# Storing the transposed normalised features in the front and loading them in the edge turns

## What was changed

In the front, SyncE stores each of the 32 transposed groups (`featT`, 128 x 512 float32, 256 KB) to a new tensor in memory, and ScalarE writes a `featT` buffer again only when the store from it has landed. In the edge turns the normalising, the transposes and the copy are gone: ScalarE issues a load of the unit's stored group at the start of a turn. The hidden chunks of the *next* unit are made in a turn, behind that turn's two exponents and ahead of the gates' exponent; those of the first unit are made ahead of the loop. TensorE makes the results of one expert and then the next unit's two hidden chunks of that expert, so that `hid` can stay single.

```diff
@@ -358,12 +358,14 @@
         self.normed, self.turned, self.featT_s, self.projected, self.kept = (
             sem(f"{tag}_{n}") for n in ("normed", "turned", "featT", "projected", "kept"))
         self.x, self.rstd, self.shift, self.ident, self.weight, self.cols, self.into = x, rstd, shift, ident, weight, cols, into
+        self.stored = [sem(f"{tag}_stored{u}") for u in (0, 1)]
 
     def act_step(self, act, n, u):
             a, f = n + 1, n + 2
             if live(a):
                 act.wait_ge(self.turned, a + 1)
                 ge(act, self.projected, a - 1)
+                ge(act, self.stored[a % 2], 16 * (a // 2))
                 act.activation(self.featT[:, (u + 1) % 2, :, :], self.b_featT[(u + 1) % 2][:, :, :], ACT.Copy).then_inc(self.featT_s, 1)
             if live(f):
                 ge(act, self.turned, f - 1)
...
@@ -384,13 +386,17 @@
                     last = pe.matmul(self.b_out[u % 2][:, v, 0:self.cols], self.featT[:, u % 2, v, :], self.weight, start=True, stop=True)
                 last.then_inc(self.projected, 1)
 
+    def sp_store(self, sp, n, to):
+        sp.wait_ge(self.featT_s, n + 1)
+        sp.dma_start(to[n], self.featT[:, n % 2, :, :].rearrange("p v i -> p (v i)")).then_inc(self.stored[n % 2], 16)
+
     def dve(self, dve, n):
         dve.wait_ge(self.projected, n + 1)
         dve.tensor_scalar(self.into[:, n * PER:(n + 1) * PER, :], self.b_out[n % 2][:, :, 0:self.cols], 1.0, None, ALU.mult).then_inc(self.kept, 1)
...
@@ -888,21 +894,32 @@
+            stored = [0]
+
+            def store(upto):
+                while stored[0] < upto:
+                    gat.sp_store(sp, stored[0], feats_dram)
+                    stored[0] += 1
+
             for n in range(GROUPS):
                 ge(sp, added, n - 1)
                 sp.dma_start(got[:, n % 2, :, :], tokens_v[:, n * PER:(n + 1) * PER, :]).then_inc(came[n % 2], 16)
                 if n == 1:
                     sp.wait_ge(sorted_s, 1)
                     sp.dma_start(keys_dram.rearrange("(p b) f -> p (b f)", p=P), from_to["sorted"][0][:, :]).then_inc(keys_out, 16)
+                store(n - 27)
             sp.wait_ge(ids_s, 1)
             sp.dma_start(ids_dram[0:P, :], from_to["sorted"][1][:, :].bitcast(U32)).then_inc(ids_out, 16)
             sp.wait_ge(ids_out, 16)
             sp.wait_ge(cleared, clears(edges_dram) * 16 + 16)
             table_v = table_dram.rearrange("(b i) c -> i b c", i=NODES)
             for c in range(GROUPS // CHUNK):
+                store(min((c + 1) * CHUNK + 1, GROUPS))
                 cols = slice(c * CHUNK * PER, (c + 1) * CHUNK * PER)
                 sp.wait_ge(gat.kept, (c + 1) * CHUNK)
                 sp.dma_start(table_v[:, cols, :], tab[:, cols, :]).then_inc(tabled, 16)
+            for u in (0, 1):
+                sp.wait_ge(gat.stored[u], 16 * (GROUPS // 2))
             sp.wait_ge(tabled, 16 * (GROUPS // CHUNK))
 
         @block.tensor
...
@@ -1205,11 +1222,11 @@
 
-        feat, featT = sb("x1_feat", [P, UNIT, FEAT]), sb("x1_featT", [P, SPAN])
+        featT = sb("x1_featT", [P, SPAN])
         hid, weighed, y = sb("x1_hid", [P, E * HC1, SPAN]), sb("x1_weighed", [P, UNIT, FEAT]), sb("x1_y", [P, UNIT, FEAT])
 
-        b_next, b_featT, b_hid, b_res = ps("b_next", [P, 512]), ps("x1_b_featT", [P, UNIT, P]), ps("x1_b_hid", [P, 2, SPAN]), ps("x1_b_res", [P, E, UNIT, FEAT])
-        b_most, b_due, b_plan = b_featT[:, 0, :], b_hid[:, 0, 0:UNITS], b_res[:, 0, :, :]
+        b_next, b_first, b_hid, b_res = ps("b_next", [P, 512]), ps("b_first", [P, P]), ps("x1_b_hid", [P, 2, SPAN]), ps("x1_b_res", [P, E, UNIT, FEAT])
+        b_most, b_due, b_plan = b_first[:, :], b_hid[:, 0, 0:UNITS], b_res[:, 0, :, :]
 
         consts_in, weights_in, drawn = (sem(f"p_{n}") for n in ("consts_in", "weights_in", "drawn"))
         prepared, shifted, spread, turned_plan, planned, init_exp = (sem(f"p_{n}") for n in (
...
@@ -1468,7 +1485,6 @@
                 step(dve.tensor_tensor(one[:, :, :], one[:, :, :], per4(first[:, :]), ALU.mult))
 
                 take(dve, res_mm, 1)
-                dve.sem_inc(hid_free, 1)
 
                 settle()
                 for e in range(E):
...
@@ -1587,38 +1603,38 @@
                 take(act, summed, 1)
                 act.dma_start(out[:, bass.ds(unit * UNIT, UNIT), :], y[:, :, :]).then_inc(out_done, 16)
 
-            def turn(mine, before):
-                for v in range(UNIT):
-                    b = mine * UNIT + v
-                    last = act.activation(feat[:, v, :], x[:, bass.ds(b, 1), :].rearrange("p o f -> p (o f)"), ACT.Identity,
-                                          bias=shift[:, bass.ds(b, 1)], scale=rstd[:, bass.ds(b, 1)])
-                last.then_inc(normed, 1)
-                take(act, turned, 1)
-                act.activation(featT[:, :], b_featT[:, :, :].rearrange("p v i -> p (v i)"), ACT.Copy).then_inc(featT_s, 1)
-                take(act, hid_free, 1)
+            def fetch(unit):
+                act.dma_start(featT[:, :], feats_dram[bass.ds(unit, 1)].rearrange("o p f -> p (o f)")).then_inc(featT_in, 16)
+
+            def hidden():
                 for c in range(E * HC1):
                     act.wait_ge(hid_mm, c + 1)
                     act.activation(hid[:, c, :], b_hid[:, c % 2, :], ACT.Gelu, bias=b1[:, c:c + 1]).then_inc(hid_s, 1)
                 act.sem_inc(hid_mm, -E * HC1)
+
+            def turn(before, after):
+                fetch(after)
                 send(before)
                 take(act, scored, 1)
                 act.activation(sc[:, :, :, :], sc[:, :, :, :], ACT.Exp).then_inc(exped, 1)
                 act.activation(fade[:, :, :], fade[:, :, :], ACT.Exp).then_inc(exped, 1)
+                hidden()
                 take(act, gap_s, 1)
                 act.activation(w_taken[:, :, :], w_taken[:, :, :], ACT.Exp, scale=1.0 / HEADS).then_inc(gap_exped, 1)
 
             act.wait_ge(planned, 1)
             more, rest, late = bounds(act)
+            fetch(planned_unit(act, 1))
+            hidden()
             with act.Fori(0, more) as t:
-                turn(planned_unit(act, t + 1), planned_unit(act, t))
+                turn(planned_unit(act, t), planned_unit(act, t + 2))
             with act.Fori(0, late) as m:
-                turn((m + UNITS - rest) & (UNITS - 1), (m + 2 * UNITS - 1 - rest) & (UNITS - 1))
+                turn((m + 2 * UNITS - 1 - rest) & (UNITS - 1), (m + UNITS + 1 - rest) & (UNITS - 1))
             send(UNITS - 1)
             act.wait_ge(out_done, 16)
 
         @block.tensor
         def _(pe):
-            pe.sem_inc(hid_free, 1)
             pe.sem_inc(res_free, 1)
             pe.wait_ge(drawn, 4)
...
@@ -1635,26 +1651,34 @@
             last.then_inc(turned_plan, 1)
             pe.wait_ge(weights_in, 64)
 
-            def turn():
-                take(pe, normed, 1)
-                for v in range(UNIT):
-                    last = pe.transpose(b_featT[:, v, :], feat[:, v, :], ident)
-                last.then_inc(turned, 1)
-                take(pe, featT_s, 1)
-                for c in range(E * HC1):
+            def hidden(chunks):
+                for c in chunks:
                     if c >= 2:
                         pe.wait_ge(hid_s, c - 1)
                     pe.matmul(b_hid[:, c % 2, :], w1[:, c // HC1, c % HC1 * P:(c % HC1 + 1) * P], featT[:, :], start=True, stop=True).then_inc(hid_mm, 1)
-                take(pe, res_free, 1)
-                take(pe, hid_s, E * HC1)
-                for e in range(E):
+
+            def results(experts):
+                for e in experts:
                     pe.matmul(b_res[:, e, :, :], ones[0:1, :], b2[0:1, e, :].unsqueeze(1).to_broadcast([1, UNIT, FEAT]), start=True, stop=False)
                     for v in range(UNIT):
                         for c in range(HC1):
                             last = pe.matmul(b_res[:, e, v, :], hid[:, e * HC1 + c, v * P:(v + 1) * P], w2[:, e * HC1 + c, :], start=False,
                                              stop=(v == UNIT - 1 and c == HC1 - 1))
-                last.then_inc(res_mm, 1)
-
+                return last
+
+            def turn():
+                take(pe, res_free, 1)
+                take(pe, hid_s, E * HC1)
+                for e in range(E):
+                    last = results((e,))
+                    if e == E - 1:
+                        last.then_inc(res_mm, 1)
+                    if e == 0:
+                        take(pe, featT_in, 16)
+                    hidden(range(e * HC1, (e + 1) * HC1))
+
+            take(pe, featT_in, 16)
+            hidden(range(E * HC1))
             pe.wait_ge(planned, 1)
             more, rest, late = bounds(pe)
             with pe.Fori(0, more):
...
@@ -1667,6 +1691,7 @@
     keys_dram = nc.dram_tensor("keys", (EDGES // FAN, FAN), F32).ap()
     slots_dram = nc.dram_tensor("slots", (EXPERTS * CAPACITY, SLOT), F32).ap()
     rows_dram = nc.dram_tensor("token_results", (TOKENS, FEAT), F32).ap()
```

(13 more changed lines are left out.)

## What the kernel has to compute

```python
x = x + _L1_ffn_ref(_layernorm(x, axis=-1), ...)
# inside it, x is the normalised input, M = 16384 nodes
h = (x_flat @ W_gat).reshape(M, HEADS, NUM_EXPERTS)
e = leaky_relu(a_src[src] + a_dst[dst])
ee = exp(e - segment_max(e, dst)[dst])
alpha = ee / (segment_sum(ee, dst)[dst] + 1e-16)
agg = segment_sum(h[src] * alpha[:, :, None], dst) + b_gat
scores = _layernorm(agg, ln_gamma, ln_beta).reshape(M, HEADS, NUM_EXPERTS).mean(1)
topk_s, topk_i = top_k(scores, 2); w = softmax(topk_s)
for ei in range(NUM_EXPERTS):
    g = where(topk_i == ei, w, 0).sum(-1)
    hh = gelu(x @ W1[ei] + b1[ei], approximate=False)
    out = out + g[..., None] * (hh @ W2[ei] + b2[ei])
```

## Where the time went without the edit

| what | value |
| --- | --- |
| median of 3 runs | 3105.24 us |
| the profiled execution's own time, and its span | 3105.39 us, 3103.0 us |
| busy: TensorE, VectorE, ScalarE, GpSimd | 1785.4, 2253.1, 1204.0, 1841.8 us |
| L1519, the gathers of table rows on GpSimd | 1024 of them, 995.5 us busy, 972 ns each |
| L1601, the Gelus on ScalarE | 256 of them, 175.9 us busy, 687 ns each |
| L1605, the exponents' table loads on ScalarE | 32 of them, 41.1 us busy, 1283 ns each |

### Its profile

One profiled execution on the slowest core, in us unless ns is written; L12 is line 12 of the kernel. 1 busy time (PEld: TensorE's weight loads), 2 busy tenths in 40 slices (PEclk: granted clock), 3 DMA queues, 4 the chain that ended last, 5 costly groups with the idle time before them and its releaser, 6 DMA issues. The chain is left out here.

```text
span 3103.0 us, 31205 instructions
## 1 busy us (share of the span) xinstructions
PE 1785.4 (58%) x8789; PEld 1237.0 (40%) x8829; DVE 2253.1 (73%) x4422; ACT 1204.0 (39%) x2447; POOL 1841.8 (59%) x1723
## 2 busy tenths in 40 slices
PE   0676664318788878366873254554455545555455
PEld 0555553215555555255772132332223323333233
DVE  7999978698999999887744366555655556555566
ACT  2676774414444444165861122222222222222222
POOL 4600024773445544365676777777777777777771
PEclk9898885559999999587966577777777777777777
DMA  5697000100111110222112212222122221222211
GB/s 213 212 357 289 4 19 23 42 30 28 38 42 40 48 43 11 85 65 67 29 37 42 39 31 42 44 42 42 33 42 44 42 40 35 42 44 42 38 37 35
DMA packets 170130, 192.35 MB, mean 62 GB/s; under 512 B 59241, under 2 KB 126096, under 8 KB 169008
## 3 DMA queue, kind: packets, MB, share of 16 engines
q1 hardware_dynamic: 107616, 118.69, 11.6%
q0 software_dynamic: 57088, 62.48, 10.6%
q10 hardware_dynamic: 5328, 9.97, 0.9%
HBM read 91.70 MB, written 105.25 MB: 63 GB/s over the span
## 5 line engine op out<-in xcount | busy, mean ns | idle before, releaser
L1519 POOL DMA_INDIRECT edge_rows<-node_table,edge_ids x1024 | 995.5, 972 | 313.1 <-issue 298.7
L1146 POOL DMA_INDIRECT token_results<-arena,token_of x160 | 249.8, 1561 | 300.6 <-ACT arena L1082 220.8
L583 DVE TENSOR_TENSOR sort_ping<-sort_pong 128x1024 f32<-128x1024 f32 (+1 forms) x232 | 395.2, 1745 | 12.6 <-ACT sort_pong L1016 8.0
L1139 POOL DMA_INDIRECT slots<-arena,send x128 | 175.8, 1373 | 372.9 <-ACT arena L1038 337.5
L583 DVE TENSOR_TENSOR sort_pong<-sort_ping 128x1024 f32<-128x1024 f32 (+1 forms) x230 | 390.0, 1737 | 8.6 <-ACT sort_ping L1016 3.6
L1641 PE MATMUL x_b_featT<-ident,x_feat 128*128 128x128 f32 x128 | 34.8, 427 | 624.8 <-PEq L1243 624.8
L1391 DVE TENSOR_TENSOR win_score<-win,masked 128x320 f32<-128x320 f32 x64 | 28.7, 490 | 446.4 <-DMA win<-edge_table,win_ids 445.1
L1158 POOL DMA_INDIRECT arena<-keys,row_ids x256 | 248.6, 971 | 149.2 <-issue 75.6
L1647 PE MATMUL x_b_hid<-x_featT,x_w 128*128 128x512 f32 x512 | 309.1, 757 | 28.3 <-PEq L1243 28.3
L1654 PEld LDWEIGHTS x_b_res<-x_w,x_hid 128*128 128x128 f32 x2048 | 245.2, 196 | 97.1 <-issue 97.1
L1641 PEld LDWEIGHTS x_b_featT<-ident,x_feat 128*128 128x128 f32 x128 | 22.9, 217 | 630.2 <-issue 630.2
(11 more groups left out here) (346 smaller groups left out, 4096.2 us busy)
## 6 DMA issues: line engine op xcount, KB each, us to landing
edge_table<-zeros SPq DMA_DIRECT2D x8, 5120.0 KB, 35.6
edge_rows<-node_table,edge_ids POOLq DMA_INDIRECT x1024
arena<-slots SPq DMA_DIRECT2D x40, 260.0 KB, 2.6
slots<-zeros SPq DMA_DIRECT2D x2, 5120.0 KB, 24.4
edge_table<-edge_rows SPq DMA_DIRECT2D x64, 160.0 KB, 2.1
out_dram<-x_y ACTq DMA_DIRECT2D x33, 256.0 KB, 4.0
x<-in_x_dram SPq DMA_DIRECT2D x4, 2048.0 KB, 16.1
adjacent<-in_adj_dram SPq DMA_DIRECT2D x32, 256.0 KB, 2.8
```

Source lines behind the costliest of these rows:

```text
L583: step(dve.tensor_tensor(vb[:, :, t, :], va[:, :, 0, :], va[:, :, 1, :], op))
L1139: pool.indirect_dma_start(slots_dram, bass.IndirectOffsetOnAxis(send[:, q:q + 1], 0), sent_feat[:, n % 2, v, :], None, bounds_check=EXPERT ...
L1146: pool.indirect_dma_start(rows_dram, bass.IndirectOffsetOnAxis(token_of[:, n % 4, r:r + 1], 0), res[:, n % 2, r, :], None, bounds_check=TO ...
L1519: pool.indirect_dma_start(rows[:, u, c, :], None, table_dram, bass.IndirectOffsetOnAxis(ids[:, u, c:c + 1], 0)).then_inc(rows_in[u], 16)
```

## Forecast, written ahead of the run

The prediction took GpSimd's back-to-back gathers to bound the edge turns and VectorE the end. From 3105.2 us, minus 2.2 us at the end plus 1.5 us in the front gave 3104.5 us, range 3099 to 3112.

## Timing with the edit

About level: a run takes 0.38% more time than it did.

The kernel after takes 3117.03 us, the median of 8 runs (3112.32 to 3119.49), against 3105.07 us of the kernel before in 8 runs beside it: a ratio of 1.0038 with a 95% interval of 1.0027 to 1.0049. It is slower by about 12 us. The profiled executions have spans of 3103.0 and 3111.3 us.

The account below looks back on a forecast made before the run.

Parts of the forecast that it names:

- no difference as the likeliest case: Whole kernel: time within 0.2% of the kernel before, chance 0.77; faster by more 0.09, slower by more 0.14.
- I expect nothing from 31 turns: Edge turns but the last ones: GpSimd's gathers bound them, so the removed work and added 256 KB load change nothing.
- The front pays 1.5 us: Front: a 256 KB store queued just ahead of the store of sources delays GpSimd's searches, plus 1.5 us.
- The last turn gains 1.9 us: Last edge turn: Gelu wait (about 1.6 us) and table load (1.28 us) go, about 1.0 us returns; gain 1.9 us.
- The one before it gains 0.3 us: Last edge turn but one: a gain of 0.3 us, making minus 2.2 us with the last turn.
- The way to the slower side: Front: ScalarE, waiting for queued stores, delays the second attention until GpSimd's searches starve, some 10 us, 3115 us; slower chance 0.14.

## Afterwards

### Why the prediction was wrong

The prediction was 3104.5 us in a range of 3099 to 3112, with no difference as the likeliest case; measured were 3117.03 us, slower by 0.38%.

**The main cause.** About 8 to 9 of the 12 us are lost in GpSimd's gathers, which are held while a VectorE instruction with two SBUF inputs that began before them runs; the rest is lost at the end, behind the last windows (3.2 us in the profile). The change moved the 256 KB store of the output from behind the Gelus to the head of ScalarE's turn, out of the way of the window's gathers; the window then landed 0.5 us sooner (4.80 us from its second gather to the first scores, was 5.29), and there more of VectorE's time with two SBUF inputs falls on the starts of gathers. In the kernel before, with that store's place alone changed, the time rose to 3115.49 us beside 3105.80 and the mean gather from 972 to 980 ns. In the kernel after, with VectorE's turn pushed 0.83 us later by six tiny writes, the time fell to 3103.78 us and the gather to 967 ns. Without the added load of 256 KB a turn it was still 3113.94 us.

**"I expect nothing from 31 turns."** This step failed, and it is the main one: the turns are set by GpSimd, so what the change does to the other engines was put at nothing. It was right that GpSimd sets the turns and that the engines relieved by the change all wait for it. What was wrong is the inference from "VectorE waits" to "when VectorE works doesn't matter". The engine on the path was itself slowed by when the engine off the path ran: 1.13 us lost in a turn where it had been 0.85, which over 31 turns is the 8.7 us. The rows had shown it: a free gather takes 0.94 us, the mean was 972 ns, so 31 us of the edge stage were already lost to something, and that was not asked after. The prediction also did not say that the store of the output would be issued at another time.

**"The front pays 1.5 us."** This term, for a feature store ahead of the store of sources in one queue, was not paid. GpSimd's wait behind the store of sources grew from 12.12 to 12.69 us, but the front did not get longer: with the feature stores alone the kernel took 3105.40 us beside 3106.99, a ratio of 1.0001 (0.9990 to 1.0011).

**"The last turn gains 1.9 us."** Right in its mechanism and size: it gained 2.2 us from its scores to the end (34.7 to 32.5 us). The wait for the Gelus and the table load went from ahead of the exponents, and about 0.9 us came back ahead of the gates' exponent.

**"The one before it gains 0.3 us."** Wrong, and of the other sign: from its scores to the end of the kernel it is 3.2 us more, and with the last turn's 2.2 us gained that turn alone lost 5.4. There VectorE waited 5.57 us for the gates' exponent in the profiled execution, and 0.18 before. The prediction had put the Gelus behind the exponents, but took no time for them: they wait for hidden chunks which TensorE makes between the results of the experts, where one expert's results take 5.8 us at the lower granted clock (2.07 + 3.78 us busy, 3056 to 3062 us), and the gates' exponent stands behind all of them. With the results of all experts made first the wait was 1.18 us there, and 1.18 to 1.40 in each turn before it, and the end 64.8 us instead of 69.2, in one profiled execution; the timed runs (3116.48 against 3117.03 us) don't resolve it. Nor was the table load saved in that turn: ScalarE still loads the exponents' table ahead of the scores in 31 of 32 turns, now in addition to one ahead of each gates' exponent.

**The way to the slower side.** It was put in the front, with the second attention held up by stores, at 3115 us. Nothing of that happened; a time near that one came by another way. The range was too narrow for a change that moves when transfers of 256 KB run beside the transfers that the path waits for.

What stays open: how the timed 12 us divide. The two profiled executions differ by 8.3 us: 2.5 us less up to the first gather of table rows, 7.5 us more from there to the scores of the last turn but one, 3.2 us more from those to the end. (The 8.7 us of longer gathers are these 7.5, the 0.8 by which the scores come sooner behind their gather, and 0.35 that lie behind the scores.) The 2.5 us are within the scatter of the profiles: that first gather begins at 1655.2 to 1659.8 us in the six kernels with feature stores and at 1657.7 and 1659.3 in the two without. The share of the end hangs on the clock granted there and is not settled to better than some 3 us. Whether the load has a small cost of its own was not resolved, and the kernel after with the output's store put back behind the window's gathers was not run.

### What to carry to other kernels

Where GpSimd's indirect gathers set the pace, VectorE's instructions with two large SBUF inputs are not free even while VectorE waits most of the time: compare the mean of a gather with its least, and if they differ, look at what VectorE had begun before the long ones and was still running 125 ns into them. In a loop where the two meet in a fixed pattern the loss is a sawtooth of their distance with a period of one gather, so moving a transfer or a wait by half a microsecond can bring or take 0.5% of a turn or more (here 0.28 us of a turn of about 43.5), and a small change should be tried at two or three phases before it is judged. And when work is moved behind another step, everything that stood behind it moves too: here it was a store, which nobody had meant to touch, that decided the result.

### What the runs showed of the hardware

- A gather that GpSimd issues takes 942 ns when free. If a VectorE instruction with two SBUF inputs (those counted ran 0.4 us or more) began at least 45 ns before it and still runs 125 ns after its start, the gather takes longer by what that instruction has left from there, with a spread of 2 to 3 ns (938 gathers). If the instruction began later than that, the gather is free, though the instruction runs beside it (131 of 133). So of two such instructions one behind the other only the first holds it (1.29 us, with 0.35 us to go in the first and 1.49 us in the second). Reductions, and instructions that read PSUM, did not hold it.
- The loss of a turn by the distance between the second window gather and the scores, median and range over 240 turns of eight kernels:

| distance, us | turns | loss, us | range |
| --- | --- | --- | --- |
| 4.3 to 4.5 | 5 | 0.77 | 0.72 to 0.86 |
| 4.5 to 4.7 | 38 | 0.94 | 0.75 to 1.01 |
| 4.7 to 4.9 | 55 | 1.13 | 0.95 to 1.35 |
| 4.9 to 5.05 | 30 | 1.25 | 1.16 to 1.46 |
| 5.05 to 5.17 | 24 | 1.44 | 1.33 to 1.54 |
| 5.17 to 5.35 | 29 | 0.5 | 0.40 to 1.76 |
| 5.35 to 5.55 | 28 | 0.57 | 0.51 to 0.62 |
| 5.55 to 5.75 | 20 | 0.69 | 0.61 to 0.83 |
| 5.75 to 6.1 | 11 | 0.97 | 0.80 to 1.07 |

- A 256 KB store issued 0 to 2.4 us behind a window's gathers made the window land about 0.5 us later and more unevenly (spread 0.36 us against 0.15 with that store early), and with that store early the gathers took 7.8 us more in all.
- With the hidden chunks made between the experts' results, VectorE's wait for the gates' exponent went by the granted clock: 5.34 to 5.57 us in the turns at 0.50, 1.23 to 1.94 us in those at 0.77 to 0.84. With all results first it was 1.18 to 1.40 us at 0.67 to 0.96.
- A dependent write of 128 x 4 on VectorE takes 0.12 to 0.14 us with its wait (six moved the scores by 0.83 us), less than the 0.2 us that I had taken from dependent arithmetic of that size.
